# Second layer's experts run over the tokens routed to them, in 18 tiles of 384 slots

**Profile.** One profiled execution on the slowest core, in us unless ns is written; L12 is line 12 of the kernel. 1 busy time (PEld: TensorE's weight loads), 2 busy tenths in 40 slices (PEclk: granted clock), 3 DMA queues, 4 the chain that ended last, 5 costly groups with the idle time before them and its releaser, 6 DMA issues.

```text
span 882.5 us, 15643 instructions
## 1 busy us (share of the span) xinstructions
PE 809.8 (92%) x4597; PEld 592.4 (67%) x4597; DVE 675.2 (77%) x1401; ACT 576.8 (65%) x1692; POOL 311.4 (35%) x265
## 2 busy tenths in 40 slices
PE   4797878788899999999989999999999999999996
PEld 2244444456677777777767777777878777777774
DVE  4677887965788877887877668588475788898977
ACT  2676656664678888888778757668573555555552
POOL 3777675640122222250035435253240031222200
PEclk9999999999999999999999999999999999999999
DMA  5000000002032211210000000000001211112101
GB/s 156 1 1 25 1 1 1 1 1 96 24 124 72 72 71 71 71 73 1 1 1 1 1 15 14 2 1 2 1 1 38 91 69 73 74 73 73 49 1 48
DMA packets 14965, 33.00 MB, mean 37 GB/s; under 512 B 3377, under 2 KB 8753, under 8 KB 13105
## 3 DMA queue, kind: packets, MB, share of 16 engines
q1 hardware_dynamic: 14896, 32.16, 10.6%
HBM read 30.98 MB, written 1.18 MB: 36 GB/s over the span
## 4 chain that ended last, share of the span: by engine, by line
PE 69%; DVE 15%; issue 9%; ACT 3%; POOL 2%; SPq 0%; DMA 0%; DVEq 0%; ACTq 0%; POOLq 0%
PE bank L522 12%; PE bank L524 11%; PE bank L523 11%; PE bank L593 5%; PE bank L1141 5%; PE bank L1142 5%; PE bank L1143 5%; PE bank L614 4%; PE bank L628 4%; PE bank L654 3%; DVE hl__x L1222 2%; DVE xn L282 2%; ACT p L726 2%; DVE negmax L821 2%; DVE k L857 1%
## 5 line engine op out<-in xcount | busy, mean ns | idle before, releaser
L726 ACT ACTIVATE p<-bank,negmax 128x128 f32<-128x128 f32 x512 | 181.0, 374 | 72.0 <-DVE negmax L821 71.6
L1222 DVE TENSOR_TENSOR hl__x<-h__x,hh__x 128x512 fp32r<-128x512 f32 (+1 forms) x240 | 191.2, 806 | 37.6 <-ACT hh__x L1198 35.8
L796 POOL TENSOR_TENSOR p<-p,rtotal 128x512 f32<-128x512 f32 x128 | 134.5, 1056 | 126.9 <-DVE rtotal L828 126.8
L821 DVE TENSOR_REDUCE negmax<-bank 128x4 f32<-128x512 f32 x128 | 87.8, 686 | 79.2 <-PE bank L524 42.9
L522 PE MATMUL bank<-xt_hi,w_lo 128*128 128x512 f32 x336 | 134.7, 401 | 1.3 <-DVE h__x L1286 0.5
L1054 POOL TENSOR_TENSOR w_hi<-w_raw,zeros 128x512 fp32r<-128x512 f32 (+1 forms) x34 | 51.1, 1502 | 236.0 <-PE bank L1143 188.3
L524 PE MATMUL bank<-xt_hi,w_hi 128*128 128x512 f32 x336 | 132.2, 393 | 0.0
L523 PE MATMUL bank<-xt_lo,w_hi 128*128 128x512 f32 x336 | 131.7, 392 | 0.0
L1196 ACT ACTIVATE h__x<-bank,b 128x512 f32<-128x512 f32 x144 | 99.1, 688 | 44.6 <-PE bank L524 24.2
L1201 ACT ACTIVATE act__x<-bank 128x512 f32<-128x512 f32 (+1 forms) x96 | 57.3, 597 | 103.2 <-PE bank L524 102.1
L726 ACT ACTIVATION_READ_ACCUMULATOR p<-bank,negmax 128x1 f32 x512 | 109.5, 214 | 0.0
(11 more groups left out here) (110 smaller groups left out, 1477.3 us busy)
## 6 DMA issues: line engine op xcount, KB each, us to landing
gate__x<-gate_rows SPq DMA_DIRECT2D x14, 1024.0 KB, 4.7
w_raw<-in_w SPq DMA_DIRECT2D x9, 512.0 KB, 4.4
w_raw<-in_w SPq DMA_DIRECT2D x8, 544.0 KB, 3.6
gate__x<-gate_rows SPq DMA_DIRECT2D x8, 256.0 KB, 3.8
x<-in_x SPq DMA_DIRECT2D x4, 256.0 KB, 4.5
ct<-in_ct SPq DMA_DIRECT2D x4, 256.0 KB, 4.9
result<-x SPq DMA_DIRECT2D x4, 256.0 KB, 2.3
aw_raw_k_x<-in_wk SPq DMA_DIRECT2D x1, 512.0 KB, 3.8
```

What stands on the lines that cost most here:

```text
L726: ins = act.activation(A.p[n % SLOTS][:, j * 128:(j + 1) * 128], bank[n % 2][:, j * 128:(j + 1) * 128], ACT.Exp, bias=negmax[:, col:col + ...
L796: p.tensor_tensor(pr, pr, rtotal[:, s:s + 4].rearrange("p (h o) -> p h o", o=1).to_broadcast([128, 4, 128]), ALU.mult).then_inc(A.normed, 1)
L821: v.tensor_reduce(negmax[:, s:s + 4], bank[n % 2][:, :].rearrange("p (h s) -> p h s", h=4), AX_X, ALU.max, negate=True).then_inc(A.maxed, 1)
L1222: v.tensor_tensor(X.h_lo[r][0:width, :], X.h[r][0:width, :], X.h_hi[r][0:width, :].bitcast(F32), ALU.subtract).then_inc(X.lo_done, 1)
```

**Timings so far.**

| what | before |
|---|---|
| median of 3 runs | 885.04 us |
| span of the profiled execution | 882.5 us |
| TensorE matmul busy | 809.8 us (92%), 4597 instructions |
| VectorE busy | 675.2 us (77%) |
| ScalarE busy | 576.8 us (65%) |
| GpSimd busy | 311.4 us (35%) |
| HBM read, written | 30.98 MB, 1.18 MB |

**Computes.**

```python
xt = x.reshape(B * S, D)                      # 2048 tokens, D = 128, after a layernorm
scores = xt @ Wg.T                            # 8 experts
topk_scores, topk_idx = jax.lax.top_k(scores, 2)
gate = jax.nn.silu(jnp.einsum('td,ehd->teh', xt, W1))   # h = 352
up = jnp.einsum('td,ehd->teh', xt, W2)
y = jnp.einsum('teh,edh->ted', gate * up, W3)
w = jnp.einsum('tke,tk->te', jax.nn.one_hot(topk_idx, E), topk_scores)
x = x + jnp.einsum('te,ted->td', w, y)
```

**Change tried.** Each normalised token row gets two further columns: its number, and its first expert. VectorE and TensorE count for every token its rank among the tokens of its two experts; from that GpSimd scatters the row with two indirect DMAs per 128 tokens to its slots in a DRAM region per expert. A plan made on VectorE gives each of 18 tiles of 384 slots its expert and its place. GpSimd gathers a tile's rows and its expert's split weights, which were written to DRAM during attention, with indirect DMAs; TensorE turns the rows, computes the expert on 384 columns and turns the output back; GpSimd scatters it with three indirect DMAs to a row per token and choice. When all tiles are sent, both rows of each token are read back, weighted and added to x. The cut diff (left out are constants, the plan, ranks and places, allocations and the parts that only drop the second layer from shared functions):

```diff
+ROW = D + 2
+SPARSE_T = 384
+RPP = SPARSE_T // 128
+PER_EXPERT = -(-TOK // SPARSE_T)
+WBUFS = 5
+REGION = PER_EXPERT * SPARSE_T
+BLOCKS = E * REGION // RPP
+NT = (2 * TOK + E * (SPARSE_T - 1)) // SPARSE_T
+SKIP = 65536.0
...
     g, u = divmod(n, UNITS)
     if l == 0:
         return None, ()
-    if u == 0:
-        return g - 1, ("rows_copy",) if g > 1 else ()
-    return g, {11: ("logits",), 12: (0, 1, 2), 13: (3, 4, 5), 14: (6, 7), 15: ("rows_turn",)}.get(u, ()) if g else ()
+    if u <= 1:
+        return g - 1, {0: ("places",), 1: ("dispatch",)}[u] if g > 1 else ()
+    return g, {11: ("logits",), 12: (0, 1, 2), 13: (3, 4), 14: (8,), 15: ("ranks",)}.get(u, ()) if g else ()
...
+        def count_vector(v, r):
+            l, t0, nt = ROUTES[r]
+            by_tile = lambda buf: buf[:, 0:E * nt].rearrange("p (e t) -> p e t", t=nt)
+            v.wait_ge(dve, route_k[0])
+            chosen, until_now = by_tile(combine), by_tile(before)
+            k = seq(v.tensor_tensor(chosen, by_tile(hot[0]), by_tile(hot[1]), ALU.add))
+            seq(v.tensor_copy(until_now[:, :, 0], carry[:, :]))
+            for i in range(1, nt + 1):
+                v.wait_ge(dve, k + i)
+                if i < nt:
+                    seq(v.tensor_tensor(until_now[:, :, i], until_now[:, :, i - 1], chosen[:, :, i - 1], ALU.add))
+                else:
+                    v.tensor_tensor(carry[:, :], until_now[:, :, i - 1], chosen[:, :, i - 1], ALU.add).then_inc(counted, 1)
...
+        def dispatch_pool(p, r):
+            l, t0, nt = ROUTES[r]
+            p.wait_ge(placed, r)
+            if r == 1:
+                p.wait_ge(cleared_slots, 16)
+            for t in range(t0, t0 + nt):
+                for i in range(2):
+                    p.indirect_dma_start(out=slots.rearrange("b (r c) -> (b r) c", c=ROW),
+                                         out_offset=bass.IndirectOffsetOnAxis(ap=place[:, i * B + t:i * B + t + 1], axis=0),
+                                         in_=xn[:, t * ROW:(t + 1) * ROW], in_offset=None,
+                                         bounds_check=E * REGION - 1, oob_is_err=False).then_inc(dispatched, 16)
...
-                if 11 <= n < 11 + 8 * 4 and n % 4 == 3:
+                if l == 0 and 11 <= n < 11 + 8 * 4 and n % 4 == 3:
 
                     e, piece = divmod((n - 11) // 4, 4)
                     split_weights(p, layers[l][1], e, e, piece // 2, piece % 2)
+                if l and 8 <= n < 8 + 4 * E:
+
+                    e, piece = divmod(n - 8, 4)
+                    sparse_split(p, layers[l][1], e, piece // 2, piece % 2)
+                r, steps = route_at(l, n)
+                if "dispatch" in steps:
+                    dispatch_pool(p, r)
...
+        def sparse_sync(sp, X):
+            load_weights(sp, X, 0)
+            for e in range(E):
+                sp.wait_ge(X.raw_split, 2 * e + 2)
+                sp.dma_start(w_split[e * 128:(e + 1) * 128, :], w_both[e % 2][:, :].bitcast(F32)).then_inc(X.kept[e % 2], 16)
+                if e + 1 < E:
+                    load_weights(sp, X, e + 1)
+        def sparse_pool(p, X):
+            dispatch_pool(p, NG - 1)
+            norm_power(p, 3, NG - 1)
+            dispatch_pool(p, NG)
+            def fetch_weights(i):
+                if i < 2:
+                    p.wait_ge(X.kept[0], 16 * (E // 2))
+                    p.wait_ge(X.kept[1], 16 * (E // 2))
+                elif i >= WBUFS:
+                    p.wait_ge(X.h_used, X.nb * (i - WBUFS + 1))
+                p.indirect_dma_start(out=X.weights(i).bitcast(F32), out_offset=None, in_=w_split[:, :],
+                                     in_offset=bass.IndirectOffsetOnAxis(ap=w_at[:, i:i + 1], axis=0),
+                                     bounds_check=E * 128 - 1, oob_is_err=False).then_inc(X.w_got[i % WBUFS], 16)
+            def fetch_rows(i):
+                if i > 2:
+                    p.wait_ge(X.x_turned, i - 2)
+                    p.wait_ge(X.aimed, i - 2)
+                p.indirect_dma_start(out=X.rows[i % 3][:, :], out_offset=None, in_=slots[:, :],
+                                     in_offset=bass.IndirectOffsetOnAxis(ap=slot_at[:, i:i + 1], axis=0),
+                                     bounds_check=BLOCKS - 1, oob_is_err=False).then_inc(X.rows_got[i % 3], 16)
+            def send(i):
+                p.wait_ge(X.aimed, i + 1)
+                p.wait_ge(X.out_ready, i + 1)
+                for r in range(RPP):
+                    p.indirect_dma_start(out=picked[:, :],
+                                         out_offset=bass.IndirectOffsetOnAxis(ap=goal[:, i * RPP + r:i * RPP + r + 1], axis=0),
+                                         in_=X.out[i % 2][:, tile(r)], in_offset=None,
+                                         bounds_check=2 * TOK - 1, oob_is_err=False).then_inc(X.sent[i % 2], 16)
+            p.wait_ge(planned, 2)
+            fetch_weights(0)
+            p.wait_ge(dispatched, 16 * 2 * B)
+            for i in range(3):
+                fetch_rows(i)
+                fetch_weights(i + 1)
+            fetch_weights(4)
+            for i in range(NT):
+                if i + 3 < NT:
+                    fetch_rows(i + 3)
+                send(i)
+                if i + WBUFS < NT:
+                    fetch_weights(i + WBUFS)
...
+            def turn_rows(i):
+                pe.wait_ge(X.rows_got[i % 3], 16 * (i // 3 + 1))
+                until(pe, X.x_split, i)
+                for r in range(RPP):
+                    ins = pe.transpose(bank[6][:, tile(r)], X.rows[i % 3][:, row(r)], ident[:, :])
+                ins.then_inc(X.x_turned, 1)
+            def up(j):
+                i, hb = divmod(j, X.nb)
+                width, c = X.width(hb), slice(hb * 128, hb * 128 + X.width(hb))
+                if hb == 0:
+                    pe.wait_ge(X.x_split, i + 1)
+                    pe.wait_ge(X.w_got[i % WBUFS], 16 * (i // WBUFS + 1))
+                until(pe, X.multiplied, j - 1)
+                for k, w in enumerate(("in", "up")):
+                    ins = three(pe, bank[2 * (j % 2) + k][0:width, 0:SPARSE_T], X.w(i, 0, w, c), X.w(i, 1, w, c),
+                                X.x_hi[i % 2][:, :], X.x_lo[i % 2][:, :])
+                ins.then_inc(X.h_ps, 1)
+            def down(j):
+                i, hb = divmod(j, X.nb)
+                width, c = X.width(hb), tile(hb)
+                ps = bank[4 + i % 2][:, 0:SPARSE_T]
+                if hb == 0:
+                    until(pe, X.out_copied, i - 1)
+                pe.wait_ge(X.hi_done, j + 1)
+                pe.wait_ge(X.lo_done, j + 1)
+                hi, lo = X.w(i, 0, "out", c, width), X.w(i, 1, "out", c, width)
+                hh, hl = X.h_hi[j % RING][0:width, :], X.h_lo[j % RING][0:width, :]
+                pe.matmul(ps, lo, hh, start=(hb == 0), stop=False)
+                pe.matmul(ps, hi, hl, start=False, stop=False)
+                pe.matmul(ps, hi, hh, start=False, stop=(hb == X.nb - 1)).then_inc(X.h_used, 1)
+            def turn_out(i):
+                pe.wait_ge(X.out_copied, i + 1)
+                until(pe, X.out_ready, i)
+                for r in range(RPP):
+                    ins = pe.transpose(bank[7][:, tile(r)], X.out_t[i % 2][:, tile(r)], ident[:, :])
+                ins.then_inc(X.out_turned, 1)
+            turn_rows(0)
+            for j in range(X.jobs + LAG + 2):
+                if j < X.jobs:
+                    up(j)
+                if 0 <= j - LAG < X.jobs:
+                    down(j - LAG)
+                if j % X.nb == 1 and j // X.nb + 1 < NT:
+                    turn_rows(j // X.nb + 1)
+                if j >= 7 and (j - 7) % X.nb == 0:
+                    turn_out((j - 7) // X.nb)
...
+        def sparse_vector(v, X):
+            norm_stats(v, 3, NG - 1)
+            norm_scale(v, 3, NG - 1)
+            for step in range(5):
+                route_vector(v, NG, step)
+            count_vector(v, NG)
+            places_vector(v, NG)
+            plan_vector(v)
...
+            for g in range(NG):
+                v.wait_ge(picked_in[g], 32)
+                for t in range(g * BPG, (g + 1) * BPG):
+                    k = seq(v.scalar_tensor_tensor(out=x[:, tile(t)], in0=ct[:, tile(t)],
+                                                   scalar=gweight[:, 2 * t:2 * t + 1], in1=x[:, tile(t)],
+                                                   op0=ALU.mult, op1=ALU.add))
+                v.wait_ge(dve, k)
+                for t in range(g * BPG, (g + 1) * BPG):
+                    ins = v.scalar_tensor_tensor(out=x[:, tile(t)], in0=y[:, tile(t)],
+                                                 scalar=gweight[:, 2 * t + 1:2 * t + 2], in1=x[:, tile(t)],
+                                                 op0=ALU.mult, op1=ALU.add)
+                ins.then_inc(summed, 1)
...
+            for i in range(2):
+                sp.wait_ge(X1.sent[i], 16 * RPP * (NT // 2))
             for g in range(NG):
```

(126 more changed lines are left out.)

397 lines of the change are left out of this document (252 added, 145 removed).

**Predicted.** TensorE was taken to bound the kernel where the change acts, with tile transfers close to that bound or over it. Sum: 885 - 200 + 120 + 30 + 20 + 5 = 860 us, range 826 to 908 us.

**Effect.** Slower: a run takes 15.2% more time than it did.

With the change the kernel takes 1020.11 us, the median of 4 runs (1018.57 to 1022.65), beside 885.43 us before (884.38 to 886.60): a ratio of 1.152, 95% interval 1.150 to 1.154. The forecast was 860 us, with a range of 826 to 908 us.

The account below looks back on a forecast made before the run.

Parts of the forecast that it names:

- The old experts' time: Second layer's experts before the change: 864 matmuls of 512 columns at 0.231 us each, 200 us in all, taken off.
- The work of a tile: Second layer's 18 expert tiles: TensorE needs about 6 us a tile, VectorE about 4.4 us, five GpSimd indirect DMAs fit.
- VectorE's three quarters of 808 and 688 ns: In the expert tiles: VectorE's operations at three quarters of their old times, about 4.4 us a tile, below TensorE.
- GpSimd's price of an indirect DMA: In the expert tiles: no row prices one; taken as a GpSimd operation's 1.06 us, five a tile fit.
- I take 6.7 us a tile, 120 us: Second layer's 18 expert tiles: time taken for each tile and for all, from TensorE's about 6 us and the transfers.
- The transfers: In the expert tiles: 1.1 MB of weights plus 0.4 MB of rows, 6 to 9 us a tile, close to bound or over.
- The clock: Second layer's experts: TensorE at full granted clock between 680 and 840 us; the sum has no term for a lower clock.
- The strongest other way: In the tiles: indirect DMAs cost GpSimd twice 1.06 us, 10.6 us a tile, kernel near 940 us; slower overall had 0.26.
- Attention, taken as 5 us longer: In attention: GpSimd's remaining weight splits and 16 scatters between softmax products; about 5 us reaches the path.
- Ahead of and behind the tiles, taken as 30 and 20 us: Before first tile: norm, routing, plan, eight scatters, gather, about 30 us; behind last: three scatters, read back, adds, store, about 20.

**Why the prediction was wrong.**

The forecast was 860 us, and the kernel took 1020. The main cause of the measured outcome is a loop of waits that runs through GpSimd's issue order. The gather of a tile's rows stood in GpSimd's program behind the scatters of the tile four before it, and these wait for that tile's output. From a tile's rows to the output that is ready, then three scatters, one fetch of weights, the gather and its landing: this made a circle of 16.2 us that had to be gone through once per tile from the fifth tile on, while TensorE was busy for half of it. With the gathers moved ahead of the scatters, no other edit and the same bytes, instructions and buffers, the kernel went from 1020.1 to 900.4 us: 119.7 of the 134.7 us by which the change is slower. The rest comes from attention, which grew by 29 us, more than the sooner gathers left over; with the weight splits spaced and the bursts of scatters cut up as well the kernel took 878.3 us, 1% below the 886.2 us of the kernel before on the same chip.

Point by point:

- **The old experts' time.** Taken as 200 us from 864 matmuls at 0.231 us; they fill 212 us with their start and tail. A miss of 12 us to the good side.
- **The work of a tile.** TensorE's need of about 6 us a tile, 0.173 us a matmul, was right: at full clock the matmuls of 384 columns start 0.17 to 0.18 us apart. VectorE's three quarters of 808 and 688 ns, 606 and 516, became 546 and 558 ns, right as a pair. GpSimd's price of an indirect DMA, taken from an ordinary operation of 1.06 us, was about 1.0 us busy in the mean and 1.27 to 1.35 us from one to the next, 6.6 us for the five of a tile.
- **The step that failed: "I take 6.7 us a tile, 120 us".** It compared what each engine and the transfers have to do per tile and took a little over the largest. Those amounts were about right for the engines, and the tiles took 258 us, 16.2 us each in the steady part. What was not asked is in which order one queue issues what depends on the end of a tile and what the next tile's beginning needs. The diff showed it: the loop calls the gather of tile i + 3, then the scatters of tile i, so the gather of tile i + 4 stands behind them, and three row buffers buy no distance that the order lets them use. By rows of before, the circle could have been summed: four issues ahead of the gather at 1.06 us, a landing of 3.6 us as the old weight load had, six transposes at 0.275 and six matmuls at 0.173 us, three ScalarE operations at the 0.6 us of the old SiLU (597 ns in the mean before the change). That is an estimate of 12.3 us a tile and of 960 us for the kernel, short of the truth but on its side. Even without this circle the 6.7 us miss a link: with the gathers sooner a tile took 7.3 us, about 5.7 us of TensorE's issues and 1.6 us in which it waited for the low half of the next rows.
- **The transfers.** "6 to 9 us a tile, close to the bound or over it": they were not the bound. Without the later fetches of weights, three quarters of the bytes, a tile still took 12.4 us in the mean, 3.8 us less; with the gathers sooner the same bytes passed at 183 to 213 GB/s and a tile took 7.3 us.
- **The clock.** The forecast had full clock and no term for it. In the tiles the granted clock was 0.70 to 0.79, with TensorE waiting for rows 6.7 us of 16.2, and matmuls of 384 columns started 0.32 us apart until it rose and 0.17 us after. From landed rows to the first scatter the loop took 6.0 us at the low level and 4.4 us at the full clock once the gathers were sooner, so the clock is 1.6 us of the 16.2, an estimate from these two turns. With the waits for rows gone the stretch ran at 1.00. The clock is a consequence here, small beside the loop.
- **The strongest other way.** I named indirect DMAs at twice the price, 940 us. The price was 1.27 to 1.35 us, not twice 1.06, and the time was worse than that: the right side for the wrong reason.
- **Attention, taken as 5 us longer.** It was 29 us longer. Two bursts of eight scatters, 10.2 us each, held the softmax products behind them back: cutting them up gave 16.6 us, of which 11.0 stand in TensorE's waits for these products and about 3.8, an estimate, in the low clock behind the two waits (0.50 for 2.8 and 4.9 us). Standing behind a load of weights that lands in 5.9 us cost another 5 to 6 us of the end, by two runs (load issued ahead of the store: 5.2 us; splits spaced: 5.5 us). The remaining 8 us of attention's growth (219.7 us beside 211.7) was not taken apart; GpSimd's 24 further pieces of splitting, 1.37 us each, are a candidate that no run tried.
- **Ahead of and behind the tiles, taken as 30 and 20 us.** They were 34 and 27 us. Behind them the last three tiles' nine scatters were issued one behind the other, 11.2 us, where I had counted three.

The Trainium skill, page "Perfetto Trace Analysis", section "DMA Instruction — SWDGE (GPSIMD)", says that the profiled end of such an instruction is the end of descriptor writing and not of the movement. The trace agrees: the gather of rows is 1.0 us long on GpSimd, and what waited for it went on 4.9 to 5.1 us after its start. Who adds up GpSimd's busy time alone misses the larger part of that link.

Matmuls of 384 columns started 0.32 us apart where the granted clock was 0.50 (851.5 to 855 us with the whole change) and 0.17 to 0.18 us apart where it was 1.00. The Trainium skill, page "TensorE: Matmul & The Clock Gate", section "Wait — 56ns, not 53.3ns?", has matmuls start their columns over 1.2 GHz apart at the low clock and over 2.4 GHz plus about 2.5 ns at the high one; worked out for 384 columns, an estimate, that is 320 and 162.5 ns. The trace agrees at the low level and is 10 to 20 ns above it at the high one, where the measured 0.17 to 0.18 us counts.

**What to carry to other kernels.**

For a pipelined loop, work out two numbers and take the larger: the most that one engine has to do per turn, and the length of every circle of waits divided by the number of turns that it reaches ahead. An engine that issues both the results of an old tile and the inputs of a new one closes such a circle by its program order, however many buffers there are; issue the prefetch ahead of whatever waits for results. Once one circle is shortened, look for the next: here the tile fell from 16.2 us only to 7.3, where a second wait was as long. And cut a burst of small issues on an engine that feeds another into short pieces: eight at 1.27 us in a row cost about 8 us, and with two at a time TensorE's waits for that engine in the stretch were gone. How long a piece may be was not tried.

**What the runs showed of the hardware.**

- An indirect DMA of 128 rows takes GpSimd 1.0 us, and in a series the next one starts 1.27 to 1.35 us after it, nearly alike for rows of 512 B (scatter), 520 B (scatter), 1560 B (gather) and 8704 B (gather). It lands, in the median, 2.2 and 2.3 us after its start for the scatters, 4.9 us for the gather of rows beside a fetch of weights and 3.3 us without, and 5.8 us for the 1.1 MB of weights.
- The clearing of the slots, 9360 KB, took 40 us to land at the start of the kernel, and the last transposes of y in the first layer came at 427.2 us instead of 424.6. That the clearing is the cause was not tried.
